# Attention scores of two heads as plain fp32 products on the two row halves of the PE array

## The diff under test

Queries and keys are each written once, in plain fp32 with the bias added: the queries by ScalarE, the keys by VectorE. The scores of a tile and a pair become two fp32 products, one for each head: head 0 contracts over partitions 0 to 63, head 1 over 64 to 127, and each writes its own PSUM bank. The zero-padded queries, their memset and the high and low parts are gone. The scores of a pair are now handed over by one signal for all tiles, and the two masks of `s_evac` go by head in place of by pair of tiles. In the last group the keys always go to `ring[1]`. Some buffers move: two of the arrays now lie where the third tree's weights are loaded later, and two scratch views move with them.

```diff
@@ -106,9 +105,11 @@
-        q_pad = sb("q_pad", [128, 2, 2, GT, 2, R], f32r)
-        k_high = sb("k_high", [128, 2, W], f32r)
-        pairT = sb("pairT", [128, 3, 2, W], f32r)
+        q_sb = sb("q_sb", [128, 2, W])
+        k_sb = sb("k_sb", [128, 2, W])
+        v_sb = sb("v_sb", [128, 2, GT, D])
+        s_sb = sb("s_sb", [128, 2, GT, 2 * R])
+        pairT = sb("pairT", [128, 2, 2, W], f32r)
...
@@ -174,7 +173,6 @@
-        k_low = pairT[:, 2, :, :]
...
@@ -182,8 +180,8 @@
-        start_own = s_sb[0:R, 0, :, :].rearrange("p a b -> p (a b)")[:, 0:TILES * LEAVES].rearrange("p (t l) -> p t l", l=LEAVES)
-        past = s_sb[0:1, 1, :, :].rearrange("p a b -> p (a b)")[:, 0:BLOCKS * LEAVES].rearrange("p (b l) -> p b l", l=LEAVES)
+        start_own = xn[:, 0:2, :].rearrange("p a b -> p (a b)")[:, 0:TILES * LEAVES].rearrange("p (t l) -> p t l", l=LEAVES)
+        past = bv_sb[0:1, 0:BLOCKS * LEAVES].rearrange("p (b l) -> p b l", l=LEAVES)
...
@@ -334,7 +330,7 @@
-            return (wo_acc[1], s_ps[1]) if nt < GT and j % 2 == 0 else (ring[0], ring[1])
+            return (wo_acc[1], ring[1]) if nt < GT and j % 2 == 0 else (ring[0], ring[1])
...
@@ -411,7 +407,7 @@
-            sp.wait_ge(prelude, 2)
+            sp.wait_ge(prelude, 1)
...
@@ -464,7 +460,6 @@
-            nc.gpsimd.memset(q_pad[:, :, :, :, :, :].bitcast(f32), 0.0).then_inc(prelude, 1)
...
@@ -579,22 +574,13 @@
-            def q_evac_hi(g, nt, j):
+            def q_evac(g, nt, j):
 
                 act.wait_ge(q_done, PAIRS * g + j + 1)
                 if j >= 2:
-                    act.wait_ge(s_done, 2 * PAIRS * g + nt // 2 * (j - 1))
-                for half in range(2):
-                    rows = slice(HD * half, HD * (half + 1))
-                    last = nc.scalar.activation(q_pad[rows, 0, j % 2, 0:nt, half, :],
-                                                qk_banks(nt, j)[0][rows, 0:nt * R].rearrange("p (t r) -> p t r", r=R),
-                                                ACT.Identity, bias=cols_sb[rows, j:j + 1])
-                last.then_inc(q_hi, 1)
-
-            def k_evac_hi(g, nt, j):
-                act.wait_ge(k_done, PAIRS * g + j + 1)
-                nc.scalar.activation(k_high[:, j % 2, 0:nt * R], qk_banks(nt, j)[1][:, 0:nt * R], ACT.Identity,
-                                     bias=cols_sb[:, PAIRS + j:PAIRS + j + 1]).then_inc(k_hi, 1)
+                    act.wait_ge(s_done, PAIRS * g + j - 1)
+                nc.scalar.activation(q_sb[:, j % 2, 0:nt * R], qk_banks(nt, j)[0][:, 0:nt * R], ACT.Identity,
+                                     bias=cols_sb[:, j:j + 1]).then_inc(q_ready, 1)
...
@@ -783,32 +766,21 @@
-            def q_evac_lo(g, nt, j):
-
-                dve.wait_ge(q_hi, PAIRS * g + j + 1)
-                for half in range(2):
-                    rows = slice(HD * half, HD * (half + 1))
-                    last = nc.vector.scalar_tensor_tensor(q_pad[rows, 1, j % 2, 0:nt, half, :],
-                                                          qk_banks(nt, j)[0][rows, 0:nt * R].rearrange("p (t r) -> p t r", r=R),
-                                                          cols_sb[rows, j:j + 1],
-                                                          q_pad[rows, 0, j % 2, 0:nt, half, :].bitcast(f32),
-                                                          ALU.add, ALU.subtract)
-                last.then_inc(q_ready, 1)
-
-            def k_evac_lo(g, nt, j):
-                dve.wait_ge(k_hi, PAIRS * g + j + 1)
-                nc.vector.scalar_tensor_tensor(k_low[:, j % 2, 0:nt * R], qk_banks(nt, j)[1][:, 0:nt * R],
-                                               cols_sb[:, PAIRS + j:PAIRS + j + 1], k_high[:, j % 2, 0:nt * R].bitcast(f32),
-                                               ALU.add, ALU.subtract).then_inc(k_ready, 1)
+            def k_evac(g, nt, j):
+                dve.wait_ge(k_done, PAIRS * g + j + 1)
+                if j >= 2:
+                    dve.wait_ge(s_done, PAIRS * g + j - 1)
+                nc.vector.tensor_scalar(k_sb[:, j % 2, 0:nt * R], qk_banks(nt, j)[1][:, 0:nt * R],
+                                        cols_sb[:, PAIRS + j:PAIRS + j + 1], None, ALU.add).then_inc(k_ready, 1)
 
             def s_evac(g, nt, j):
                 if j >= 2:
                     dve.wait_ge(o_done, PAIRS * g + j - 1)
-                for tp in range(nt // 2):
-                    dve.wait_ge(s_done, 2 * PAIRS * g + nt // 2 * j + tp + 1)
-                    nc.vector.tensor_tensor(s_sb[0:R, j % 2, 2 * tp:2 * tp + 2, :].rearrange("p t (h r) -> p (t h) r", h=2),
-                                            s_ps[tp][0:R, 0:2 * HW].rearrange("p (b r) -> p b r", r=R),
-                                            mask_sb[:, :].unsqueeze(1).to_broadcast([R, 4, R]), ALU.mult).then_inc(s_ready, 1)
+                dve.wait_ge(s_done, PAIRS * g + j + 1)
+                for half in range(2):
+                    nc.vector.tensor_tensor(s_sb[0:R, j % 2, 0:nt, half * R:(half + 1) * R],
+                                            s_ps[half][0:R, 0:nt * R].rearrange("p (t r) -> p t r", r=R),
+                                            mask_sb[:, :].unsqueeze(1).to_broadcast([R, nt, R]), ALU.mult).then_inc(s_ready, 1)
...
@@ -915,8 +886,7 @@
-                        q_evac_lo(g, nt, j)
-                        k_evac_lo(g, nt, j)
+                        k_evac(g, nt, j)
...
@@ -1140,25 +1109,23 @@
+                if j:
+                    pe.wait_ge(s_ready, 2 * (PAIRS * g + j))
+
                 for t in range(nt):
-                    if t % 2 == 0:
-                        if j:
-                            pe.wait_ge(s_ready, 2 * PAIRS * g + nt // 2 * (j - 1) + t // 2 + 1)
-                    for n, (a, b) in enumerate(PRODUCTS):
-                        last = nc.tensor.matmul(s_ps[t // 2][0:R, t % 2 * 2 * R:(t % 2 + 1) * 2 * R],
-                                                (k_low if a else k_high)[:, j % 2, t * R:(t + 1) * R],
-                                                q_pad[:, b, j % 2, t, :, :].rearrange("p h r -> p (h r)"),
-                                                start=(n == 0), stop=(n == 2), skip_group_check=True)
-                    if t % 2:
-                        last.then_inc(s_done, 1)
+                    for half in range(2):
+                        rows = slice(HD * half, HD * (half + 1))
+                        last = nc.tensor.matmul(s_ps[half][0:R, t * R:(t + 1) * R], k_sb[rows, j % 2, t * R:(t + 1) * R],
+                                                q_sb[rows, j % 2, t * R:(t + 1) * R], start=True, stop=True,
+                                                skip_group_check=True)
+                last.then_inc(s_done, 1)
 
             def mix(g, nt, j):
                 pe.wait_ge(v_ready, PAIRS * g + nt // 2 * (j // 2 + 1))
                 if j:
                     pe.wait_ge(o_lo, PAIRS * g + j)
+                pe.wait_ge(s_ready, 2 * (PAIRS * g + j + 1))
                 for t in range(nt):
-                    if t % 2 == 0:
-                        pe.wait_ge(s_ready, 2 * PAIRS * g + nt // 2 * j + t // 2 + 1)
...
@@ -1276,7 +1243,7 @@
-                                pe.wait_ge(k_ready, PAIRS * g + j - 1)
+                                pe.wait_ge(k_ready, PAIRS * g + j)
                         elif j < 2 or j % 2 == 0:
                             pe.wait_ge(v_ready, PAIRS * g + j // 2 * 2 + 2)
                         elif j == 5 and nxt:

...
```

More of the change, by code:

```diff
@@ L84 @@
 AT_W2 = AT_PROBST + TILES * ROWS
-BEHIND = 2 * 2 * GT * 2 * ROWS + 2 * W + 3 * 2 * W + 2 * KD * W
+BEHIND = 2 * 2 * W + 2 * GT * D + 2 * GT * 2 * ROWS + 2 * 2 * W + 2 * KD * W
 assert AT_W2 + W2_TREE <= ARENA + BEHIND and W1_TREE <= AT_W2 - AT_SOFT
@@ L93, in build_program @@
     R = ROWS
-    HW = GT * R // 2
     TL, LR = TREES * TILES, LEAF_ROWS
@@ L138, in build_program @@
         xT2 = sb("xT2", [128, KD, W])
-        v_sb = sb("v_sb", [128, 2, GT, D])
-        s_sb = sb("s_sb", [128, 2, GT, 2 * R])
         bv_sb = sb("bv_sb", [128, INNER])
@@ L221, in build_program @@
         q_done = sem("q_done")
-        q_hi = sem("q_hi")
-        k_hi = sem("k_hi")
         q_ready = sem("q_ready")
@@ L629, in _ @@
             split_hi(6)
-            q_evac_hi(0, GT, 0)
-            k_evac_hi(0, GT, 0)
+            q_evac(0, GT, 0)
             def attention(g, nt, nxt):
@@ L635, in attention @@
                     if j < PAIRS:
-                        q_evac_hi(g, nt, j)
-                        k_evac_hi(g, nt, j)
+                        q_evac(g, nt, j)
                     for i in late_pieces(g, j):
@@ L652, in attention @@
                     if j == PAIRS + 1 and nxt:
-                        q_evac_hi(g + 1, nxt, 0)
-                        k_evac_hi(g + 1, nxt, 0)
+                        q_evac(g + 1, nxt, 0)
             for g in range(GROUPS):
@@ L901, in _ @@
                 v_evac(0, GT, 0, tp)
-            q_evac_lo(0, GT, 0)
-            k_evac_lo(0, GT, 0)
```

(4 more changed lines are left out.)

## The computation

```python
h = tok(x)                                   # (64, 37, 256)
x = layernorm(h)
q = (x @ Wq + bq).reshape(b, l, 16, 64)      # k and v likewise
scores = jnp.einsum('blhd,bmhd->bhlm', q, k) * scale
attn = jnp.einsum('bhlm,bmhd->blhd', scores, v)
h = h + attn.reshape(b, l, 1024) @ Wo + bo
h = h + ffn(layernorm(h))                    # three routed trees, softmax attention
```

## Where the time went without the edit

| | before |
|---|---|
| time, median of 3 runs | 646.46 us (645.71 to 647.21) |
| profiled execution | 644.47 us, span 642.5 us |
| PE busy | 569.3 us (89%) |
| PE weight loads busy | 522.1 us (81%) |
| VectorE (DVE) busy | 369.2 us (57%) |
| ScalarE (ACT) busy | 245.2 us (38%) |
| GpSimd (POOL) busy | 204.0 us (32%) |
| mean granted PE clock | 0.95 |

### One profiled run, no edit

The page is one execution under the profiler, slowest core; times in us unless marked ns, Lnnn a source line. Parts: engine busy times, 40 slices in busy tenths (PEclk is TensorE's granted clock), DMA queues, the critical chain, the costliest instruction groups (busy, mean ns, idle before and its releaser), DMA issues.

```text
span 642.5 us, 12459 instructions
## 1 busy us (share of the span) xinstructions
PE 569.3 (89%) x4535; PEld 522.1 (81%) x4535; DVE 369.2 (57%) x876; ACT 245.2 (38%) x524; POOL 204.0 (32%) x171
## 2 busy tenths in 40 slices
PE   4699999999999999999999999882029999999886
PEld 4689999999899989999899998771029988888784
DVE  5577385657666484746757675747214545555355
ACT  5263143413342133413343143330006656666462
POOL 2042011201230030300310056021777777457173
PEclk9699999999999999999999999996559999999889
DMA  9699400200002000100000000048349999999346
GB/s 333 232 386 386 167 2 1 87 1 2 1 1 87 1 2 1 44 2 1 2 1 1 1 1 2 2 135 256 115 156 308 309 302 335 327 282 298 110 122 180
DMA packets 59382, 79.96 MB, mean 124 GB/s; under 512 B 6937, under 2 KB 50313, under 8 KB 58745
## 3 DMA queue, kind: packets, MB, share of 16 engines
q1 hardware_dynamic: 52988, 64.03, 29.9%
q0 software_dynamic: 6336, 15.15, 8.1%
HBM read 41.54 MB, written 37.62 MB: 123 GB/s over the span
## 4 chain that ended last, share of the span: by engine, by line
PE 80%; DVE 6%; POOL 4%; DMA 3%; issue 3%; ACT 3%; SPq 0%; DVEq 0%; ACTq 0%; POOLq 0%
PE bank L1135 16%; PE bank L1124 10%; PE bank L1176 9%; PE bank L1093 8%; PE bank L1148 7%; PE bank L1357 7%; PE bank L1342 6%; PE bank L1164 6%; PE bank L1332 3%; POOL xs L534 3%; DMA ys<-over_y 2%; PE bank L1407 2%; PE bank L1387 1%; PE bank L1205 1%; PE bank L1363 1%
## 5 line engine op out<-in xcount | busy, mean ns | idle before, releaser
L1135 PE MATMUL bank<-sb_xT,sb_arena 128*128 128x448 f32 (+1 forms) x576 | 120.7, 356 | 3.2 <-DVE sb_v_sb L781 1.9
L589 ACT ACTIVATE sb_q_pad<-bank,sb_cols_sb 64x448 fp32r<-64x448 f32 (+1 forms) x96 | 57.5, 599 | 160.1 <-PE bank L1135 159.5
L1135 PEld LDWEIGHTS bank<-sb_xT,sb_arena 128*128 128x128 f32 x576 | 99.4, 190 | 12.3 <-issue 3.8
L791 DVE SCALAR_TENSOR_TENSOR sb_q_pad<-bank,sb_cols_sb,sb_q_pad 64x448 fp32r<-64x448 f32 (+1 forms) x96 | 61.8, 644 | 65.6 <-ACT sb_q_pad L589 64.4
L1007 DVE COPY over_xsT<-bank 128x256 f32<-128x256 f32 x105 | 44.5, 424 | 67.3 <-PE bank L1332 64.3
L534 POOL DMA_INDIRECT xs<-over_xn_all,sb_x_raw x66 | 62.5, 947 | 40.2 <-DVE sb_x_raw L989 20.4
L1176 PE MATMUL bank<-sb_arena,sb_pairT 128*112 128x256 f32 x528 | 73.6, 287 | 0.0
L1332 PE MATMUL bank<-sb_id_sb,over_xs 128*128 128x128 f32 x210 | 41.2, 278 | 35.7 <-DMA over_xs<-xs 35.7
L1124 PE MATMUL bank<-sb_arena,sb_xT 128*112 128x256 f32 x528 | 68.7, 287 | 1.5 <-DVE sb_xT L774 1.4
L1176 PEld LDWEIGHTS bank<-sb_arena,sb_pairT 128*112 128x112 f32 x528 | 64.5, 175 | 6.1 <-issue 0.4
L1332 PEld LDWEIGHTS bank<-sb_id_sb,over_xs 128*128 128x128 f32 x210 | 29.7, 144 | 46.1 <-DMA over_xs<-xs 36.0
(11 more groups left out here) (112 smaller groups left out, 883.1 us busy)
## 6 DMA issues: line engine op xcount, KB each, us to landing
xs<-sb_xT SPq DMA_DIRECT2D x3, 4480.0 KB, 26.0
over_xs<-xs SPq DMA_DIRECT2D x105, 128.0 KB
ys<-over_y SPq DMA_DIRECT2D x105, 128.0 KB
sb_x_raw<-x SPq DMA_DIRECT2D x11, 672.0 KB, 6.1
sb_h_all<-weights SPq DMA_DIRECT2D x9, 512.0 KB, 5.3
over_w<-w SPq DMA_DIRECT2D x3, 1056.0 KB
over_w<-w SPq DMA_DIRECT2D x3, 1040.0 KB
out<-over_out SPq DMA_DIRECT2D x5, 448.0 KB, 3.4
```

What stands on the lines that cost most here:

```text
L589: last = nc.scalar.activation(q_pad[rows, 0, j % 2, 0:nt, half, :], qk_banks(nt, j)[0][rows, 0:nt * R].rearrange("p (t r) -> p t r", r=R), ...
L791: last = nc.vector.scalar_tensor_tensor(q_pad[rows, 1, j % 2, 0:nt, half, :], qk_banks(nt, j)[0][rows, 0:nt * R].rearrange("p (t r) -> p t ...
L1135: last = nc.tensor.matmul(bank[:, 0:nt * R], in_w(at, k, 128 * j, 128, a), xT[:, b, k, 0:nt * R], start=(n == 0), stop=(n == 5))
```

## Forecast, written ahead of the run

The prediction took TensorE to bound the attention, busy 83.51 of 85 us in a full group. It added 14.5 us from the scores and 5 us from the evacuations, about 19 us, to reach 627 us, range 617 to 648.

## On the chip

The edit saved 2.4% of the run time.

| | before | after |
|---|---|---|
| time, median | 646.09 us (4 runs) | 630.23 us (4 runs, 629.57 to 631.5) |
| profiled execution | 644.47 us, span 642.5 us | 629.57 us, span 627.3 us |
| PE busy | 569.3 us | 555.9 us |
| DVE busy | 369.2 us | 312.1 us |
| ACT busy | 245.2 us | 186.2 us |

The ratio of after to before is 0.976 (0.9731 to 0.9789): 15.9 us faster, where 627 us was predicted.

What follows compares the result with a forecast made beforehand.

Steps and rivals of the forecast that it cites:

- That the row halves run side by side: Attention scores on TensorE: the two heads' products overlap as the mix's column halves do, giving about 0.92 us a pair.
- The way to a slower kernel that the prediction named: Attention scores: row halves or their weight loads go one after the other, about 1.6 us a pair, near 657 us; slower 0.18.
- The size of that gain: Attention scores: 0.33 us less a pair, over 44 pairs (last group at half width), 14.5 us in all.
- the mix's 0.92 us: Attention's mix, 16 fp32 instructions of 112 columns in the trace before, taken as the new scores' time, down from 1.25 us.
- the change of shape: Between scores and mix on TensorE: switching the array's shape could eat some of the gain; no size given.
- The evacuations: Query and key evacuations: shorter passes and chain free only TensorE's idle time in full groups and the last, 5 us.
- The sum: Whole kernel: 14.5 us from scores plus 5 us from evacuations, together about 19 us.

## Review

### Why the time fell by 15.9 us, and where the prediction was off

**Main cause.** The time fell for two reasons, which bring more together than apart. TensorE's scores of a pair and four tiles take 0.97 us in place of 1.25, since the fp32 products of the two heads run side by side on the two row halves of the array; and the shorter evacuations of queries and keys no longer hold up the transposes at the ends of the groups. The new products behind the old, long evacuations gained 5.3 us; the short evacuations with the old products gained 5.4 us; both together 15.9 us. What comes only with both is 5.2 us by these times. By the traces, from the first group's transposes to the feed-forward, it is 2.6 us (7.19 and 5.95 us apart, 15.71 together), so that its size is known only roughly.

**That the row halves run side by side: right, and it decides the sign.** The prediction took this from the mix, whose column halves overlapped. In the trace after, two instructions start 6 to 7 ns apart and the next two 98 ns after them. With the same products issued head by head the scores took 1.45 us and the kernel 648.56 us, slower than before (ratio 1.0051, 1.003 to 1.0071), and slower than the 639.83 us of the old products with the same short evacuations. So plain fp32 in itself is no gain here, only the two heads at once make it one. The way to a slower kernel that the prediction named, halves that do not overlap and 657 us, is thereby real, though part of the instructions still overlapped in that run. The Trainium skill, TensorEngine Tiling (Array Packing), section Key Properties, says that tiles work independently, loading weights and multiplying in parallel; the trace agrees, as loads of 174 ns follow each other in pairs 98 ns apart.

**The size of that gain: 14.5 us predicted as 44 pairs of 0.33 us; too large.** The step that failed is to take the mix's 0.92 us for the scores, and to give each pair of the last group half of the gain. The scores took 0.97 us: two instructions every 98 ns where the mix has two every 96, and 186 ns in place of 147 from the first instructions to the second pair, where the weight loads have 112 columns (174 ns) in place of 64 (136 ns). That leaves 0.28 us in each of the 40 pairs of four tiles. In the last group, with two tiles a pair, the scores went only from 0.62 to 0.58 us, 0.04 us in each of 8 pairs. Next to the scores a little is given back: the values' products that follow them directly once in each group take 3.03 us in place of 2.84, and the scores that follow the transposes 1.04 us, so that a full group keeps about 8 x 0.28 - 0.19 - 0.07 = 1.98 us. With the short evacuations in both, a full group went from 73.25 to 71.39 us, 1.86 us. The same section of the Trainium skill says that a change of the tiling mode drains TensorE; the 0.19 us of the values agree with it, though no run here took the change of shape out. Five groups of 1.98 us and 0.3 us of the last make 10.2 us; from the first group's transposes to the feed-forward's first ones, the new products made 9.8 us (448.59 us with the short evacuations alone, 438.83 after).

**The evacuations: 5 us predicted, from TensorE's idle time before the change; near with the old products, too small with the new.** Put into the kernel before, the short evacuations gained 5.4 us. The step that failed is to take that size for the kernel after. The chain from the last pair's projection over ScalarE's and VectorE's evacuations to the normalisation and the transposes lasts 6.4 us with long evacuations and doesn't get shorter when TensorE does. Once the scores are faster, TensorE comes to the transposes earlier and waits longer: 1.51 us of idle time in a full group where there had been 0.88. From the first group's transposes to the feed-forward, the short evacuations took 3.7 us of idle time from TensorE with the old products and 6.5 us with the new. With long evacuations put back into the new kernel it took 639.66 us, 9.4 us more than after. With the long ones kept except in the last two pairs of each full group it took 632.4 us, though VectorE's work in a group was 44.18 us against 36.38. So most of the cost lies at the end of the group, not in the load. What stays of it, 2.2 us, fits the last group, which kept its long evacuations there: from its transposes to the feed-forward's first ones took 97.48 us, against 95.14 after.

**The sum.** 14.5 and 5 us were predicted, 19.5 together. Measured on top of one another in this order, 5.4 us for the evacuations and 10.5 us, the rest of the 15.9, for the products; the first was about right as a first step, the second 4 us too large. That 5.4 came so near to 5 is in part luck: the estimate was one of idle time, of which only 3.7 us went. In the first group TensorE's busy time fell by 1.6 us as well, at a granted clock of 0.95 against 0.93 before (means of that stretch). These splits are good to some 2 us, as the interval of the short evacuations alone is 0.9867 to 0.9941. In the trace the gain ends where the groups end: the feed-forward's first transposes start 15.0 us earlier and the kernel ends 15.2 us earlier.

**What stays open.** The single handover of the scores for all tiles, the moved buffers and the memset that is gone were not tried by themselves. In a full group 1.86 us fell where the products account for about 1.98, which leaves them nothing to explain there.

### What to carry to other kernels

When an engine that sets the pace gets faster, work out anew which chains of the other engines it will now have to wait for: the idle time of today understates what a shorter chain is worth tomorrow. Look at the places where the pipeline is not deep, here the end of a group, and not at the average load. Products that use half of the array's rows paid here when instructions for the two halves alternated (630.23 us); issued half by half they gave the whole gain back (648.56 us).

### What the runs showed of the hardware

With all products of head 0 ahead of those of head 1 I had expected no overlap but at the seam, and 1.6 to 1.7 us for the scores of four tiles. They took 1.45 us, with three pairs of starts 3 to 7 ns apart, the first of them at the sixth instruction where head 0 alone has eight: TensorE seems to have begun head 1 early. Which half a record belongs to the trace doesn't tell, but the durations support the reading. In the kernel after only the first instruction of each head is long (347 ns, in three cases 317) and the later ones last 258; with head 0 ahead the first and the sixth last 347 ns, in all 40 blocks of sixteen. In the last group, where head 0 has four instructions, the first two last 347 ns and all eight start in pairs 12 to 15 ns apart.

On VectorE and ScalarE a pass over 64 partitions took as long as one over 128 (683 against 684 ns, 630 against 635 ns, for 448 elements each), so that handling the two heads in one pass halved its cost.
